# A Flamingo block on one core: the register loop over pairs of steps, written out on five engines

**Trace summary.** How to read it: one execution, slowest core, us unless ns; L and a number is a source line. 1 busy time by engine, 2 the same in 40 slices (tenths; PEclk the granted TensorE clock), 3 DMA queues, 4 the chain that set the end, 5 groups by cost and what they waited for, 6 DMA issues and landing times.

```text
span 1095.7 us, 33564 instructions
## 1 busy us (share of the span) xinstructions
PE 1015.1 (93%) x10494; PEld 833.1 (76%) x10494; DVE 917.7 (84%) x3635; ACT 717.5 (65%) x1392; POOL 569.5 (52%) x901
## 2 busy tenths in 40 slices
PE   3567999999999999999999999999999999999986
PEld 3456888887878887778888877888887778887764
DVE  5647888998988889988888898988888988888764
ACT  3334677676767776767677667676776767676664
POOL 1355655556556555555565556556655555564310
PEclk8888999999999999999999999999999999999998
DMA  6555555445545554455455444544554455445000
GB/s 174 77 89 88 88 99 78 78 80 89 98 84 84 97 77 72 75 94 93 76 92 93 69 76 79 96 86 78 96 78 76 77 87 96 80 64 78 22 10 20
DMA packets 101452, 88.93 MB, mean 81 GB/s; under 512 B 15880, under 2 KB 101392, under 8 KB 101392
## 3 DMA queue, kind: packets, MB, share of 16 engines
q1 hardware_dynamic: 101392, 88.18, 47.3%
HBM read 28.89 MB, written 8.39 MB: 34 GB/s over the span
## 4 chain that ended last, share of the span: by engine, by line
PE 45%; DVE 40%; issue 10%; ACT 2%; DVEq 1%; DMA 1%; SPq 1%; POOL 0%; POOLq 0%; ACTq 0%
PE bank L501 14%; DVE unused L1040 13%; PE bank L443 12%; DVE mix L1077 9%; PE bank L434 5%; DVE inv_sum L1058 5%; PE bank L489 4%; PE bank L473 3%; DVE max_part L1050 3%; DVE neg_max L1040 2%; PE bank L457 2%; PE bank L425 2%; DVE oT_lo L1083 1%; DVE x2T_lo L959 1%; PE bank L509 1%
## 5 line engine op out<-in xcount | busy, mean ns | idle before, releaser
L1284 POOL TENSOR_SCALAR_AFFINE_SELECT w_nat<-w_nat 128x512 f32<-128x512 f32 x256 | 158.5, 638 | 282.8 <-ACT w_nat L786 282.8
L1040 DVE CUSTOM_DVE_ANT_0 unused<-bank,cst 128x128 f32<-128x128 f32 x1024 | 230.4, 285 | 33.3 <-PE bank L457 31.3
L501 PE MATMUL bank<-ew_hi,x2T_hi 128*128 128x512 f32 x512 | 217.0, 424 | 3.8 <-DVE mix L1077 3.8
L786 ACT ACTIVATE w_nat<-bank 128x512 f32<-128x512 f32 x256 | 142.0, 596 | 103.1 <-PE bank L473 100.7
L803 ACT ACTIVATE bank<-bank 128x512 f32<-128x512 f32 x256 | 144.8, 574 | 96.4 <-PE bank L501 95.5
L501 PE MATMUL bank<-ew_hi,x2T_lo 128*128 128x512 f32 x512 | 202.2, 395 | 0.0
L501 PE MATMUL bank<-ew_lo,x2T_hi 128*128 128x512 f32 x512 | 201.9, 394 | 0.0
L1077 DVE SCALAR_TENSOR_TENSOR mix<-bank,w_tok,mix 128x256 f32<-128x256 f32 x448 | 186.7, 476 | 12.5 <-ACT bank L803 12.3
L501 PEld LDWEIGHTS bank<-ew_hi,x2T_hi 128*128 128x128 f32 x512 | 96.2, 188 | 30.7 <-DVE mix L1077 13.7
L457 PE MATMUL bank<-KS,QS 96*128 96x128 bf16 x1024 | 96.3, 223 | 23.7 <-DVE neg_max L1040 19.0
L1058 DVE RECIPROCAL inv_sum<-bank 128x256 f32<-128x256 f32 x64 | 112.0, 1750 | 2.6 <-PE bank L489 2.6
(11 more groups left out here) (138 smaller groups left out, 2197.0 us busy)
## 6 DMA issues: line engine op xcount, KB each, us to landing
KS<-k_part SPq DMA_DIRECT2D x192, 128.0 KB, 4.6
QS<-q_part SPq DMA_DIRECT2D x192, 128.0 KB, 4.6
x_in<-in_x_dram SPq DMA_DIRECT2D x32, 256.0 KB, 2.9
c_in<-in_ctx_dram SPq DMA_DIRECT2D x32, 256.0 KB, 4.6
x_res<-in_x_dram SPq DMA_DIRECT2D x32, 256.0 KB, 5.2
out_dram<-y SPq DMA_DIRECT2D x32, 256.0 KB, 2.8
w_nat<-in_L_ffn_expert_w_dram SPq DMA_DIRECT2D x8, 256.0 KB, 4.4
QS<-max_row SPq DMA_DIRECT2D x128, 4.0 KB, 1.7
```

The lines of the kernel that those rows point to most:

```text
L501: last = mm(bank[:, :], l, r, start=n == 0, stop=n == len(terms) - 1)
L786: nc.scalar.activation(eT[:, u, :, :], banks[T_BANK[u]][:, :].rearrange("p (g t) -> p g t", g=4), ACT.Exp).then_inc(exp_ready, 1)
L1040: last = v.tensor_tensor_reduce(unused[:, u % 2, g, :], bank[:, g * P:(g + 1) * P], causal, -1.0, 3.4e38, ALU.add, ALU.min, accum_out=neg_ ...
L1284: g.affine_select(eT[:, u, :, :], eT[:, u, :, :], pattern=[[0, 4], [1, P]], compare_op=ALU.is_ge, fill=0.0, base=0, channel_multiplier=-1) ...
```

**Old kernel.**

| | before |
|---|---|
| time, median of 3 runs | 1100.03 us (1097.1 to 1102.53) |
| profiled execution, its own time | 1097.45 us |
| its span | 1095.7 us |
| TensorE granted clock, mean | 0.982 |
| instructions in the profile | 33,564 |
| PE busy | 1015.1 us (93%), 10494 matmuls |
| DVE busy | 917.7 us (84%) |
| ACT busy | 717.5 us (65%) |
| POOL busy | 569.5 us (52%) |

**Computes.**

```python
x = x + tanh(g_xattn[0]) * attention(layernorm(x), ctx_1024, ctx_1024, wq, bq, wk, bk, wv, bv, wo, bo)
# attention: q, k, v projections, 16 heads of 16, q scaled by 16 ** -0.5,
#            softmax over the valid scores, output projection
x = x + tanh(g_ffn[0]) * ffn(layernorm(x), gate_w, expert_w, expert_b, combine_w)

def ffn(tokens, gate_w, expert_w, expert_b, combine_w):
    probs = softmax(einsum('bsh,eh->bse', tokens, gate_w))
    top2_w, top2_idx = top_k(probs, 2)
    expert_out = silu(einsum('nh,edh->ned', flat, expert_w) + expert_b[None])
    mixed = sum(take_along_axis(expert_out, top2_idx) * top2_w)
    return einsum('bsh,dh->bsd', mixed, combine_w)
```

**Modification.** The loop `eng.Fori(first, NPAIR - 1, 2)` goes, and all steps from 1 to 38 are issued with i a plain number, on the sync, tensor, scalar, vector and GpSimd engines alike. Waits, buffers, data instructions and their order stay; the values of waits and the addresses of transfers become constants. `first` is 10 and `NPAIR` 32 here. As r, `step` now gets i itself, which has the same parity as what it got in the loop.

```diff
         def run_steps(eng, step):
 
-            first = STAGES + 1 + (NPAIR - STAGES - 1) % 2
-            for i in range(1, first):
-                step(i, i)
-            with eng.Fori(first, NPAIR - 1, 2) as i:
-                step(i, first)
-                step(i + 1, first + 1)
-            for i in range(NPAIR, NPAIR + STAGES - 1):
+            for i in range(1, NPAIR + STAGES - 1):
                 step(i, i)
```

**Estimate beforehand.** In the 22 loop steps, TensorE's matmuls together with VectorE were taken to bound the kernel. Written out at 31.16 us, the steps take 685.5 instead of 693.84 us: 1100.0 - 8.3 = 1091.7 us, range 1088.0 to 1096.5 us.

**After the run.** New time over old: 0.9921, so faster.

The written-out kernel takes 1091.57 us (median of 6 runs, 1088.64 to 1092.78); the kernel before takes 1099.95 us (median of 6). The ratio is 0.9921, with a 95% interval from 0.9898 to 0.9944: 8.4 us, or 0.8%, less.

What follows compares the result with a forecast made beforehand.

Steps and rivals of the forecast that it cites:

- All of this lies on the path: 22 loop steps: the whole step stretches, 31.54 us against 31.16 us written out, so all 8.3 us go.
- TensorE's idle time: Loop steps: it grows from 0.92 to 1.19 us in two steps, and the modelled busy times grow with it.
- The jump back: Eleven branches back in the loop: most of the difference lies in every step, not in the branch.
- without a branch back: Second loop step, no branch ahead: still 31.49 us, against 31.75 us for the first loop step.
- The rival, instruction fetch in straight code: Fetching code for 22 more steps: 1.09 us each adds 24.0 us, less 8.3, giving 1115.8 us; slower had chance 0.06.

**Why the prediction was right.**

**The price was read from the kernel's own written-out steps, and it held.** The prediction took 31.16 us for a written-out step and 31.54 us for a looped one, multiplied the difference by 22, got 8.3 us and forecast 1091.7 us. Measured were 31.17 us a step, 8.00 us over the 22 steps and 1091.57 us in the median. That the median came within 0.2 us of the forecast is partly luck, since single runs spread over 4 us. The price of the step is not: it is the mean of 22 steps. Eighteen of them took 31.11 to 31.17 us, and four took some 0.9 us more together.

**The main cause is VectorE's register work in the loop, with ScalarE's behind it.** With VectorE alone written out the 22 steps took 687.89 us instead of 693.84: 5.95 of the 8.00 us. With ScalarE written out as well they took 686.04 us, another 1.85 us, against 685.84 us with all five. In the loop each engine computes the numbers that its waits are compared with by register instructions in its own stream; on VectorE these were 979 and 41.4 us in the 22 steps. At one place, between computing `w_tok` and the first use of it, they left VectorE idle for 0.20 us in nearly every step, 4.3 us in total by the waits; written out, `mix` began 0.17 us sooner. 21 times that is 3.6 us, so this place explains at most some three fifths of VectorE's 5.95 us. Another place is between the add that makes `x` and its statistics, which stood 0.80 us apart in the loop and 0.71 us written out; the rest wasn't shared out over places. Where ScalarE's 1.85 us arise wasn't followed to a place.

**"All of this lies on the path" was right for the saving, and says nothing on the register work.** VectorE's was 1.88 us a step, and the step shrank by 0.36 us in all. When all engines kept the loop, but with ten steps in a turn instead of two (1100.18 us in all), VectorE still had 36 register instructions a step from the fourth step of a turn on, and those steps took 31.26 us, 0.1 us more than written out.

**Where the prediction looked for the time was partly off.** It named TensorE first and pointed to TensorE's idle time, which grew from 0.92 to 1.19 us in two steps; TensorE's busy time grew by more, from 61.41 to 61.88 us. Both were effects: with TensorE alone written out the time stayed (ratio 0.9997, 0.9979 to 1.0015) and the 22 steps lost 0.51 us. TensorE's queue had 20.6 us of register work, and almost none of it showed.

**The jump back was rightly taken as small**, for a body of two steps: the step with the jump took 31.58 us, the one without 31.49 us. The 31.75 us of the first looped step, which the prediction set against the 31.49 us "without a branch back", is no price of a jump, since the loop is entered without one. A jump is not small as such, as the ten-step body shows below.

**The rival, instruction fetch in straight code, did not come at its price.** The prediction took 1.09 us of idle time of TensorE, where the loop is left, as the price of fetching code, and put it at once a step, 1115.8 us in all (its own terms give 1115.7). That reading was wrong. The written-out kernel has the same idle time at the same place, ahead of the same matmul, without a loop to leave. Timeline of TensorE, before and then after:

```profile
1008.59 0.61 PE L457 MATMUL bank<-KS,QS 96*128 96x128 bf16 x8 [1.09 <-issue]
```

```profile
1003.60 0.61 PE L451 MATMUL bank<-KS,QS 96*128 96x128 bf16 x8 [1.27 <-issue]
```

The step from 31 to 32 takes 28.95 us in both. Much more code was fetched all the same: in the 22 steps the instruction queues (packets, MB, share) carried, before and then after,

```profile
q8 instruction: 6, 0.10, 0.1%
q14 instruction: 4, 0.03, 0.0%
```

```profile
q8 instruction: 59, 0.97, 0.7%
q14 instruction: 49, 0.40, 0.3%
```

and the step came to 31.17 us in the mean. If the four longer steps after are due to fetches, which no run shows, the price was 0.9 us in all and not 24.0.

By the Trainium skill, "Runtime: NRT & Kernel Launch", section "Instruction fetch mechanics", a sequencer streams straight code ahead of execution, and the crossing from one block to the next is mostly hidden. The trace after agrees: 108 packets of code in 22 steps at 31.17 us in the mean.

**What to carry to other kernels.**

If a kernel holds both a looped and a written-out form of the same step, time a recurring instruction in both: the difference times the count was the whole answer here, to 0.3 us. To see which engine pays, write out one engine's program at a time; look for register instructions in the gaps of the engine that others wait for, not at the engine that is busiest or has the most idle time. Compare steps on the timeline: all engines written out and only TensorE and VectorE written out had medians of 1091.57 and 1091.7 us, while their 22 steps took 685.84 and 687.83 us. Check first how well a stretch that no change touches repeats (here 185.59 to 185.81 us in eight traces).

**What the runs showed of the hardware that was not expected.**

**A jump back over a long body is dear, and TensorE's clock makes it dearer.** With two steps a turn TensorE's branch took 0.21 us in most turns and the step with it lost 0.09 us. With ten steps a turn TensorE's branch took 4.10 us and VectorE stood still for 3.01 us after its own. TensorE was idle for 2.98 us. In that stretch the granted clock was 0.84 in the mean, then 0.50 for 3.84 us, which is the lower level of 1.2 GHz, then 0.74 in the mean over 4.00 us, and 1.00 from 637.00 us on. The step took 37.03 us, 5.8 us more than its neighbour's 31.21 us. About 3 us of that are the standstill. For the rest an estimate from the windows is 3.84 * 0.50 + 4.00 * 0.26 = 3.0 us, if TensorE's work there scales with the clock: the four groups of eight small matmuls behind the standstill took 0.65 us each instead of 0.40 to 0.44. Code was fetched at the jump. The instruction queues in the step with it:

```profile
q8 instruction: 5, 0.08, 1.2%
q14 instruction: 9, 0.07, 1.2%
```

That is 14 packets, where written-out steps have 5 in the mean. The loop of two steps, once it ran, needed none: from 370 us to its end at 998.24 us no packet of code shows in the kernel before. By the Trainium skill, in the same section of "Runtime: NRT & Kernel Launch", a taken branch whose target isn't in the current window of code forces a fetch before execution goes on. The trace agrees for the body of ten steps (3.01 us of standstill with fetches) and shows neither for the body of two.

**The same step needs fewer register instructions later in a long turn**: with ten steps a turn, 43 on VectorE and 26 on ScalarE in the second step of a turn, 36 and 17 from the fourth on, and with them the step fell from 31.48 to about 31.26 us. Which instructions go, and why, wasn't followed.
